# Field step: time step and field folded into the products by ScalarE, which also clips from PSUM; border-row products as four row tiles

## The chip, the cores and the metric

The kernel runs on one core of one Trainium2 chip. The metric is the device time of one execution in microseconds (us). The engines named here are TensorE (PE in the rows, PEld for its weight loads), VectorE (DVE), ScalarE (ACT), GpSimd (POOL) and SyncE (SP, which issues most of the DMAs; "SPq" and "ACTq" mark DMA issues of SP and ScalarE).

## What is computed

The program is a chain of four layers. The change lies in the first of them, the field step on 16 fields of 512 x 512 float32; the three that follow (a transformer block, an expert adapter, a rotation) are not touched.

```python
def _L0_cond_ref(f, A_grid, B_grid, dt):
    # _grad, _grad2: central first and second differences along an axis,
    # with one-sided formulas of 3 and 4 points in the first and last row or column
    Af = A_grid[None] * f[:, None]
    Bf = B_grid[None] * f[:, None]
    gradv_Af = _grad(Af[:, 0], 1) + _grad(Af[:, 1], 2)
    gradvv_Bf = _grad2(Bf[:, 0], 1) + _grad2(Bf[:, 1], 2) + _grad(_grad(Bf[:, 2], 2), 1) + _grad(_grad(Bf[:, 2], 1), 2)
    df = -gradv_Af + gradvv_Bf * 0.5
    f_new = f + df * dt[:, None, None]
    return jnp.maximum(f_new, 0.0)
```

## The kernel before

`field_step` holds a field as 128 partitions x 4 row blocks x 512 columns, 2048 numbers in each partition, 1 MB. It walks over 16 samples, and every buffer of a sample exists twice (index `u = n % 2`). The order of the work is written out by hand: each engine has its own program, and semaphores join them.

VectorE multiplies the field by the grids. L198 to L202 give `flow` (the part that is differenced along the rows with the first-difference matrix), L203 gives `b0f` (second difference along the rows). L206 to L210 give the three "sides" `after_f`, `before_f` and `centre_f`, which hold the differences along the columns. L190, inside the helper `finish`, takes the finished sum of the sample before out of PSUM, multiplies it by half the time step and adds the field. `link` marks an instruction on a semaphore and waits for it, so that the next one on VectorE sees its result.

TensorE (`term`, L140) adds six terms for each sample into four PSUM banks, one for each row block: `slope` on `flow`, `curve` on `b0f`, `edge` on `rim`, and the identity `eye` on each of the three sides. A term is four products, which stand as eight passes in the trace. `rim` holds the border rows of neighbouring row blocks, on 12 partitions.

SP loads the constants and the first two fields. Then, for each sample in this order, it waits for `flow_ready` and issues two copies of three rows each into `rim` (L124, L125), waits for `b0f_ready` and issues two more (L127, L128), waits until `finish` of the sample before has read its field, and issues the load of the next field (L106). ScalarE clips the result (Relu, L218) and issues its store (L220). When all is stored, the next stage begins (`prepare`, from L277).

The diff touches `field_step` and the constant `edge_rows`.

Of the kernel before, what the change touches and what calls it, by code (L numbers as in the profile page):

```python
# [21 lines left out]
ALU = mybir.AluOpType  # L22
ACT = mybir.ActivationFunctionType

P = 128
# [4 lines left out]
TB = S // P  # L30
# [46 lines left out]
def field_step(nc, x, A_grid, B_grid, dt, slope_blocks, curve_blocks, edge_rows, edge_coefs, x1):  # L77
# [3 lines left out]
    with ExitStack() as ctx:  # L81
        sb = lambda name, shape, t=F32: ctx.enter_context(nc.sbuf_tensor(name, shape, t))
        sem = lambda name: ctx.enter_context(nc.semaphore(name))
        a0, a1, b0, b1, b2 = (sb(f"grid_{n}", [P, TB, D]) for n in ("a0", "a1", "b0", "b1", "b2"))
        after, before, centre = (sb(f"grid_{n}", [P, TB, D]) for n in ("after", "before", "centre"))
        field, total, flow, b0f, after_f, before_f, centre_f = (
            [sb(f"{n}{u}", [P, TB, D]) for u in range(2)] for n in ("field", "total", "flow", "b0f", "after_f", "before_f", "centre_f"))
        b2f, a0f = sb("b2f", [P, TB, D]), sb("a0f", [P, TB, D])
        slope, curve, edge = sb("slope_sb", [P, TB, P]), sb("curve_sb", [P, TB, P]), sb("edge_sb", [P, TB, P])
        eye = sb("eye", [P, P])  # L90
        rim = [sb(f"rim{u}", [P, D]) for u in range(2)]
        half_dt, coefs = sb("half_dt", [P, B]), sb("coefs", [P, 2, 2, 4])
        ends, flow_ends = sb("ends", [P, TB, 2, 4]), sb("flow_ends", [P, TB, 2, 4])
        ends_f, flow_ends_f = sb("ends_f", [P, TB, 2, 4]), sb("flow_ends_f", [P, TB, 2, 4])
        sums = [ctx.enter_context(nc.psum_tensor(f"sums{u}", [P, TB, D], F32)) for u in range(2)]
        consts_in, grids_in, bands_in, dve_step, cleared = (sem(n) for n in ("consts_in", "grids_in", "bands_in", "dve_step", "cleared"))
        field_in, rim_in, stored = ([sem(f"{n}{u}") for u in range(2)] for n in ("field_in", "rim_in", "stored"))
        flow_ready, b0f_ready, sides_ready, summed, finished, clipped = (
            sem(n) for n in ("flow_ready", "b0f_ready", "sides_ready", "summed", "finished", "clipped"))

        with nc.Block() as block:

            @block.sync
            def _(sp):
                rows = lambda t: t.rearrange("(t p) c -> p t c", p=P)
                load_field = lambda n: sp.dma_start(field[n % 2][:], rows(x[n])).then_inc(field_in[n % 2], 16)  # L106
                load_field(0)
                for dst, src in ((b2, B_grid[2]), (a0, A_grid[0]), (a1, A_grid[1]), (b1, B_grid[1]), (b0, B_grid[0])):
                    sp.dma_start(dst[:], rows(src)).then_inc(grids_in, 16)
                sp.dma_start(coefs[:], edge_coefs.partition_broadcast(P)).then_inc(consts_in, 16)  # L110
                sp.dma_start(half_dt[:], dt.partition_broadcast(P)).then_inc(consts_in, 16)
                for dst, src in ((slope, slope_blocks), (curve, curve_blocks), (edge, edge_rows)):
                    sp.dma_start(dst[:, 0:TB, :].rearrange("p t c -> p (t c)"), src[:, 0:TB * P]).then_inc(bands_in, 16)
                sp.dma_start(eye[:], edge_rows[:, TB * P:TB * P + P]).then_inc(bands_in, 16)
                load_field(1)
                for n in range(B):
                    u = n % 2
                    if n < 2:
                        sp.wait_ge(cleared, 1)
                    else:  # L120

                        sp.wait_ge(summed, n - 1)
                    sp.wait_ge(flow_ready, n + 1)
                    sp.dma_start(rim[u][0:3, :], flow[u][P - 1:P, 0:3, :]).then_inc(rim_in[u], 16)  # L124
                    sp.dma_start(rim[u][3:6, :], flow[u][0:1, 1:4, :]).then_inc(rim_in[u], 16)  # L125
                    sp.wait_ge(b0f_ready, n + 1)
                    sp.dma_start(rim[u][6:9, :], b0f[u][P - 1:P, 0:3, :]).then_inc(rim_in[u], 16)  # L127
                    sp.dma_start(rim[u][9:12, :], b0f[u][0:1, 1:4, :]).then_inc(rim_in[u], 16)  # L128
                    if n >= 1 and n + 1 < B:

                        sp.wait_ge(finished, n)
                        load_field(n + 1)

            @block.tensor
            def _(t):
# [7 lines left out]
                for n in range(B):  # L143
                    u = n % 2
                    if n >= 2:
                        t.wait_ge(finished, n - 1)
# [4 lines left out]
                    t.wait_ge(rim_in[u], 64 * (n // 2 + 1))  # L151
                    term(u, lambda q: edge[:, q, :], lambda q: rim[u][:])
# [6 lines left out]
            def _(pool):  # L159
                for u in range(2):  # L160
# [6 lines left out]
            def _(v):  # L167
# [5 lines left out]
                v.wait_ge(consts_in, 32)  # L173
                v.wait_ge(grids_in, 16 * 5)
                link.mark(v.tensor_scalar(half_dt[:], half_dt[:], 0.5, None, ALU.mult))
                link(v.tensor_scalar(b2[:], b2[:], 0.5, None, ALU.mult))
                link.mark(v.tensor_tensor(flow_ends[:], ends_of(b2), coef(0), ALU.mult))
                link.mark(v.tensor_tensor(ends[:], ends_of(b1), coef(1), ALU.mult))
                link(v.tensor_tensor(ends_f[:], ends_of(a1), coef(0), ALU.mult))
                link.mark(v.tensor_tensor(ends[:], ends[:], ends_f[:], ALU.subtract))  # L180
                link.mark(v.tensor_tensor(after[:], b1[:], a1[:], ALU.subtract))
                link.mark(v.tensor_tensor(before[:], b1[:], a1[:], ALU.add))
                link(v.tensor_scalar(centre[:], b1[:], -2.0, None, ALU.mult))

                def finish(n):
                    u = n % 2
                    v.wait_ge(summed, n + 1)
                    if n >= 2:
                        v.wait_ge(stored[u], 16 * (n // 2))
                    v.scalar_tensor_tensor(total[u][:], sums[u][:], half_dt[:, n:n + 1], field[u][:], ALU.mult, ALU.add).then_inc(finished, 1)  # L190

                inner = lambda t: t[:, :, 1:D - 1]
                for n in range(B):
                    u = n % 2
                    f = field[u]
                    v.wait_ge(field_in[u], 16 * (n // 2 + 1))
                    link.mark(v.tensor_tensor(flow_ends_f[:], flow_ends[:], ends_of(f), ALU.mult))
# [1117 lines left out]
```

## Time and profile before

| | us |
|---|---|
| median of 3 runs | 4777.39 (4770.36 to 4782.34) |
| span of the profiled execution, first to last instruction | 4771.2 |
| TensorE busy in it | 4186.0 (88%) |
| VectorE busy | 2611.2 (55%) |
| ScalarE busy | 2466.4 (52%) |
| VectorE's first field sample starts | 27.8 |
| next stage begins | 377.7 |

The profiled execution is one execution; its span lies inside the range of the three timed runs. Shares over the whole span mix the field step with the long layers behind it, so the views that count are those cut to the first 400 us. Times inside the trace are counted from the first instruction.

### The profile page before, as it was taken

The page shows a single profiled execution, that of the slowest core. Times are in us where ns is not written, and L with a number is a line of the kernel's source. Part 1 is how long each engine was busy: PE and PEld are TensorE (multiplying, and loading weights), DVE is VectorE, ACT ScalarE, POOL GpSimd, SP SyncE. Part 2 cuts the span into 40 slices and gives each one's busy share as a digit, 9 for nine tenths or more (in the row PEclk, how much of TensorE's full clock was granted, in tenths as well). Part 3 has the DMA queues.
Part 4 walks back from the last instruction along what each step waited for, and adds up shares of the span by engine and source line. Part 5 has one row for each costly group of instructions (what it writes and reads, how often), then busy time and mean ns, then how long its engine had stood idle before and what let it go on. Part 6 is the DMA issues. An engine that isn't in the chain of part 4 may idle for free.

```text
span 4771.2 us, 70346 instructions
## 1 busy us (share of the span) xinstructions
PE 4186.0 (88%) x25480; PEld 3020.1 (63%) x25720; DVE 2611.2 (55%) x5784; ACT 2466.4 (52%) x4664; POOL 1289.7 (27%) x653
## 2 busy tenths in 40 slices
PE   6994898989889888988889898988889898988887
PEld 3442676766667676766667676766667676766665
DVE  8993546364554546364554546364555536464553
ACT  0001746456473746456473746456473746556472
POOL 0001141423223141423323141423324141423313
PEclk9996999999999999999999999999999999999998
DMA  3224636455363636445363636455363636445361
GB/s 123 107 98 139 186 126 200 135 151 166 110 194 107 186 126 199 135 144 173 110 189 111 186 126 200 135 147 165 106 195 113 182 130 183 145 129 183 98 185 45
DMA packets 530310, 700.10 MB, mean 147 GB/s; under 512 B 45216, under 2 KB 250832, under 8 KB 529968
## 3 DMA queue, kind: packets, MB, share of 16 engines
q1 hardware_dynamic: 512560, 660.98, 45.4%
q10 hardware_dynamic: 16896, 33.56, 1.8%
q8 instruction: 209, 3.42, 0.3%
q14 instruction: 133, 1.09, 0.1%
q0 software_dynamic: 512, 1.05, 0.1%
HBM read 527.20 MB, written 33.62 MB: 118 GB/s over the span
## 4 chain that ended last, share of the span: by engine, by line
PE 56%; DVE 11%; SPq 7%; ACT 6%; issue 5%; DMA 3%; POOL 3%; another core or an unknown queue 0%; POOLq 0%; DVEq 0%; ACTq 0%
PE bank L840 34%; SPq L535 6%; PE bank L921 5%; PE bank L885 5%; PE bank L909 4%; PE bank L944 4%; PE bank L910 2%; DVE prob L1099 2%; DMA stack<-parts 2%; DVE parts L1174 2%; DMA V<-in_L_cond_W 1%; ACT probT L713 1%; ACT prob L692 1%; DVE parts L1084 1%; PE bank L849 1%
## 5 line engine op out<-in xcount | busy, mean ns | idle before, releaser
L619 POOL TENSOR_TENSOR w<-w_raw,w 128x1024 fp32r<-128x1024 f32 x240 | 580.6, 2419 | 2033.8 <-ACT w L683 1902.3
L692 ACT ACTIVATE prob<-prob,low 128x512 f32<-128x512 f32 x1024 | 736.7, 719 | 166.0 <-DVE low L1099 166.0
L1174 DVE TENSOR_TENSOR parts<-gel,parts 128x512 fp32r<-128x512 f32 x256 | 261.5, 1021 | 893.6 <-ACT parts L808 893.6
L713 ACT ACTIVATE probT<-bank 128x512 f32<-128x512 f32 x1024 | 608.3, 594 | 244.3 <-PE bank L921 229.5
L921 PE MATMUL bank<-ident,prob 128*128 128x128 f32 x4096 | 638.7, 280 | 96.4 <-ACT probT L713 67.9
L1099 DVE CUSTOM_DVE_ANT_0 prob<-bank,prob 128x512 f32<-128x512 f32 x1024 | 696.8, 681 | 0.0
L921 PEld LDWEIGHTS bank<-ident,prob 128*128 128x128 f32 x4096 | 500.9, 144 | 204.3 <-issue 77.2
L909 PE MATMUL bank<-stack 128*128 128x512 f32 x1024 | 485.2, 476 | 101.1 <-DMA stack<-parts 54.5
L1098 DVE COPY fence<-cur 128x1 f32<-128x1 f32 x1024 | 155.7, 152 | 664.4 <-PE bank L910 325.7
L619 POOL TENSOR_TENSOR stack<-V,stack 128x1024 fp32r<-128x1024 f32 x144 | 352.0, 2446 | 597.3 <-ACT stack L683 593.4
L840 PE MATMUL bank<-xT,stack 128*128 128x512 f32 x1920 | 490.1, 404 | 24.9 <-DVE xT L1070 13.9
L885 PE MATMUL bank<-xT,w 128*128 128x512 f32 x1152 | 419.5, 466 | 59.0 <-POOL w L619 59.0
L840 PEld LDWEIGHTS bank<-xT,stack 128*128 128x128 f32 x1920 | 360.0, 191 | 140.2 <-DVE xT L1070 34.1
L804 ACT ACTIVATE gel<-bank,b_col 128x512 f32<-128x512 f32 x256 | 176.1, 688 | 505.7 <-PE bank L840 505.7
L840 PE MATMUL bank<-xT,w 128*128 128x512 f32 x1536 | 379.7, 396 | 0.0
L683 ACT ACTIVATE w<-w_raw 128x1024 fp32r<-128x1024 f32 x240 | 253.9, 1058 | 242.3 <-PE bank L840 219.7
L840 PE MATMUL bank<-w,parts 128*128 128x512 f32 x1536 | 372.2, 393 | 6.3 <-DVE parts L1174 6.3
L840 PE MATMUL bank<-stack,parts 128*128 128x512 f32 x1536 | 373.6, 392 | 0.0
L840 PE MATMUL bank<-w,xT 128*128 128x512 f32 x1536 | 369.5, 398 | 1.8
L840 PEld LDWEIGHTS bank<-w,parts 128*128 128x128 f32 x1536 | 287.2, 188 | 77.4 <-DVE parts L1174 13.3
L840 PEld LDWEIGHTS bank<-w,xT 128*128 128x128 f32 x1536 | 286.2, 188 | 78.6 <-DVE xT L1110 8.8
L840 PEld LDWEIGHTS bank<-xT,w 128*128 128x128 f32 x1536 | 288.3, 188 | 68.5
(174 smaller groups left out, 5809.9 us busy)
## 6 DMA issues: line engine op xcount, KB each, us to landing
prob<-in_fside_Bx16xSxS SPq DMA_DIRECT2D x512, 512.0 KB, 4.9
stack<-parts SPq DMA_DIRECT2D x1024, 128.0 KB, 2.4
V<-in_L_cond_W SPq DMA_DIRECT2D x256, 256.0 KB, 3.6
w_raw<-in_L_cond_W SPq DMA_DIRECT2D x256, 256.0 KB, 2.9
field<-in_x SPq DMA_DIRECT2D x16, 1024.0 KB, 5.4
x<-total ACTq DMA_DIRECT2D x16, 1024.0 KB, 5.9
xin<-x SPq DMA_DIRECT2D x16, 1024.0 KB, 5.6
w_raw<-in_L_cond_Wv SPq DMA_DIRECT2D x64, 256.0 KB, 2.8
```

Source lines behind the costliest of these rows:

```text
L535: sp.dma_start(stack[g % 2][DH * quad:DH * (quad + 1), j, :, :].bitcast(F32), parts[DH * j:DH * (j + 1), q:q + step + 1:step, :].bitcast(F ...
L619: pool.tensor_tensor(w[s][:, 1, :], w_raw[s], w[s][:, 0, :].bitcast(F32), ALU.subtract).then_inc(w_lo[s], 1)
L683: act.activation(w[s][:, 0, :], w_raw[s], ACT.Copy).then_inc(w_hi[s], 1)
L692: act.activation(prob[:, i, :], prob[:, i, :], ACT.Exp, bias=low[:, i:i + 1], scale=-1.0, accum_out=total[:, g % 2, i:i + 1]).then_inc(exp ...
L713: act.activation(probT[:, i % 8, :], turned[e % 2][:], ACT.Copy).then_inc(turned_copied[e % 2], 1)
L840: mm = t.matmul(dst, stat(hs, k), mov(hm, k), start=start and n == 0, stop=stop and n == count - 1)
L885: mm = t.matmul(proj[c][:], weight(0, hs)[:, KB * c + k, :], xT[hm][:, k, :], start=n == 0, stop=n == len(QK_TERMS) - 1)
L909: t.matmul(score[i % 2][:], stack[g % 2][:, j, 0, q * P:(q + 1) * P], stack[g % 2][:, j, 1, :], start=True, stop=False)
L921: mm = t.transpose(turned[e % 2][:, k * P:(k + 1) * P], prob[:, i, k * P:(k + 1) * P], ident[:])
L944: mm = t.matmul(context[g % 2][DH * j:DH * (j + 1), q * P:(q + 1) * P], V[:, k, P * g + DH * j:P * g + DH * (j + 1)], probT[:, HG * (q % 2 ...
L1099: v.tensor_tensor_reduce(prob[:, i, :], score[i % 2][:], prob[:, i, :], -1.0, MIN_START, ALU.add, ALU.min, low[:, i:i + 1]).then_inc(score ...
L1174: v.tensor_tensor(parts[:, 2 * (f % 2) + 1, :], gel[:, f % 2, :], parts[:, 2 * (f % 2), :].bitcast(F32), ALU.subtract).then_inc(g_lo, 1)
```

## The change

ScalarE prepares each sample with two passes: `scaled` is the field times half the time step, and `centre_f` is `centre` times half the time step plus one. VectorE forms its products from `scaled`, and multiplies `centre_f` by the unscaled field, so that the sum in PSUM is already the new field. `finish` (L190) is gone. ScalarE clips straight out of PSUM, and TensorE waits for that (`clipped`) instead of `finished`.

The border rows move: each row block has its own group of 32 partitions in `rim` with up to four rows in it, and its edge product uses those 32 rows of the array alone (`tile_position`). The four copies of three rows become twelve copies of one row on SP's queue. The load of the next field still stands behind them and now waits for `sides_ready` of the sample before. `half_dt` is loaded first of all; ScalarE starts when the constants are done (`halved`). `product` takes the place of `b2f` and `a0f`, with one more wait between its uses.

```diff
@@ block.sync
+                sp.dma_start(half_dt[:], dt.partition_broadcast(P)).then_inc(consts_in, 16)
                 load_field(0)
...
-                sp.dma_start(half_dt[:], dt.partition_broadcast(P)).then_inc(consts_in, 16)
...
+                    def rim_rows(t, of, down):
+                        for q in range(TB - 1):
+                            to, at = (q + 1, q) if down else (q, q + 1)
+                            row = P - 1 if down else 0
+                            sp.dma_start(rim[u][DH * to + t:DH * to + t + 1, :], of[u][row:row + 1, at, :]).then_inc(rim_in[u], 16)
+
                     sp.wait_ge(flow_ready, n + 1)
-                    sp.dma_start(rim[u][0:3, :], flow[u][P - 1:P, 0:3, :]).then_inc(rim_in[u], 16)
-                    sp.dma_start(rim[u][3:6, :], flow[u][0:1, 1:4, :]).then_inc(rim_in[u], 16)
+                    rim_rows(0, flow, True)
+                    rim_rows(1, flow, False)
                     sp.wait_ge(b0f_ready, n + 1)
-                    sp.dma_start(rim[u][6:9, :], b0f[u][P - 1:P, 0:3, :]).then_inc(rim_in[u], 16)
-                    sp.dma_start(rim[u][9:12, :], b0f[u][0:1, 1:4, :]).then_inc(rim_in[u], 16)
+                    rim_rows(2, b0f, True)
+                    rim_rows(3, b0f, False)
                     if n >= 1 and n + 1 < B:
 
-                        sp.wait_ge(finished, n)
+                        sp.wait_ge(sides_ready, n)
                         load_field(n + 1)
@@ block.tensor
                     if n >= 2:
-                        t.wait_ge(finished, n - 1)
+                        t.wait_ge(clipped, n - 1)
...
-                    t.wait_ge(rim_in[u], 64 * (n // 2 + 1))
-                    term(u, lambda q: edge[:, q, :], lambda q: rim[u][:])
+                    t.wait_ge(rim_in[u], 16 * 4 * (TB - 1) * (n // 2 + 1))
+                    for q in range(TB):
+                        t.matmul(sums[u][:, q, :], edge[DH * q:DH * q + DH, :], rim[u][DH * q:DH * q + DH, :], start=False, stop=False,
+                                 tile_position=(DH * q, 0))
@@ block.vector
-                    v.scalar_tensor_tensor(total[u][:], sums[u][:], half_dt[:, n:n + 1], field[u][:], ALU.mult, ALU.add).then_inc(finished, 1)
...
-                    v.wait_ge(field_in[u], 16 * (n // 2 + 1))
...
+                    v.wait_ge(scaled_ready, 2 * n + 1)
+                    link.mark(v.tensor_tensor(flow_ends_f[:], flow_ends[:], ends_of(fs), ALU.mult))
+                    link(v.tensor_tensor(product[:], b2[:], fs[:], ALU.mult))
                     link.mark(v.tensor_reduce(tips_of(flow[u]), flow_ends_f[:], mybir.AxisListType.X, ALU.add))
-                    link.mark(v.tensor_tensor(inner(flow[u]), b2f[:, :, 2:D], b2f[:, :, 0:D - 2], ALU.subtract))
...
+                    link(v.tensor_tensor(inner(flow[u]), product[:, :, 2:D], product[:, :, 0:D - 2], ALU.subtract))
+                    link(v.tensor_tensor(product[:], a0[:], fs[:], ALU.mult))
+                    v.tensor_tensor(flow[u][:], flow[u][:], product[:], ALU.subtract).then_inc(flow_ready, 1)
+                    v.tensor_tensor(b0f[u][:], b0[:], fs[:], ALU.mult).then_inc(b0f_ready, 1)
...
+                    v.wait_ge(scaled_ready, 2 * n + 2)
+                    link(v.tensor_tensor(inner(centre_f[u]), inner(centre_f[u]), inner(f), ALU.mult))
                     if n:
-                        finish(n - 1)
...
+                        v.wait_ge(sides_ready, n)
+                    link(v.tensor_reduce(tips[:], ends_f[:], mybir.AxisListType.X, ALU.add))
+                    v.tensor_tensor(tips_of(centre_f[u]), tips[:], tips_of(f), ALU.add).then_inc(sides_ready, 1)
@@ block.scalar
+                def scale(n):
+                    u = n % 2
+                    act.wait_ge(field_in[u], 16 * (n // 2 + 1))
+                    if n >= 2:
+
+                        act.wait_ge(sides_ready, n - 1)
+                    act.activation(scaled[u][:], field[u][:], ACT.Copy, scale=half_dt[:, n:n + 1]).then_inc(scaled_ready, 1)
+                    if n >= 2:
+
+                        act.wait_ge(summed, n - 1)
+                    act.activation(centre_f[u][:], centre[:], ACT.Identity, bias=one[:, 0:1], scale=half_dt[:, n:n + 1]).then_inc(scaled_ready, 1)
+
+                act.wait_ge(cleared, 1)
+                act.wait_ge(halved, 2)
+                for n in range(2):
+                    scale(n)
                 for n in range(B):
                     u = n % 2
-                    act.wait_ge(finished, n + 1)
-                    act.activation(total[u][:], total[u][:], ACT.Relu).then_inc(clipped, 1)
+                    act.wait_ge(summed, n + 1)
+                    if n >= 2:
+                        act.wait_ge(stored[u], 16 * (n // 2))
+                    act.activation(total[u][:], sums[u][:], ACT.Relu).then_inc(clipped, 1)
                     act.wait_ge(clipped, n + 1)
                     act.dma_start(x1[n].rearrange("(t p) c -> p t c", p=P), total[u][:]).then_inc(stored[u], 16)
+                    if n + 2 < B:
+                        scale(n + 2)
```

## Rows read from the trace of the kernel before

**Rows 1.** The page's first line.

```profile
span 4771.2 us, 70346 instructions
```

**Rows 2.** Timeline, first two samples and next stage: start, duration, engine, line, operation.

```profile
27.82 0.19 DVE L197 TENSOR_TENSOR flow_ends_f<-flow_ends,field 128x32 f32<-128x32 f32 x1
...
46.18 0.18 DVE L197 TENSOR_TENSOR flow_ends_f<-flow_ends,field 128x32 f32<-128x32 f32 x1
...
377.69 0.35 SPq L277 DMA_DIRECT2D ident<-in_identity  x1
```

**Rows 3.** Windows: length; busy PE, PEld, DVE, ACT, POOL; clock; DMA share; GB/s.

```profile
100.00:348.00 248.00, 248.00 (x579) 109.91 (x578) 246.75 (x157) 22.94 (x12) 0.00 (x0) 1.00 0.29 103
```

**Rows 4.** Waits from 60 to 360 us: total, times, longest.

```profile
DVE total L190 <- PE sums L140: 1.9, 1, 1.9
```

**Rows 5.** Timeline of VectorE, one sample.

```profile
109.96 0.18 DVE L197 TENSOR_TENSOR flow_ends_f<-flow_ends,field 128x32 f32<-128x32 f32 x1
...
112.48 2.27 DVE L200 TENSOR_TENSOR flow<-b2f 128x2040 f32<-128x2040 f32 x1
114.67 2.28 DVE L201 TENSOR_TENSOR a0f<-grid_a,field 128x2048 f32<-128x2048 f32 x1
116.99 2.29 DVE L202 TENSOR_TENSOR flow<-flow,a0f 128x2048 f32<-128x2048 f32 x1
...
121.40 2.35 DVE L190 SCALAR_TENSOR_TENSOR total<-sums,half_dt,field 128x2048 f32<-128x2048 f32 x1
123.66 0.18 DVE L206 TENSOR_TENSOR ends_f<-ends,field 128x32 f32<-128x32 f32 x1
...
130.56 0.18 DVE L197 TENSOR_TENSOR flow_ends_f<-flow_ends,field 128x32 f32<-128x32 f32 x1
```

**Rows 6.** Timeline of TensorE, first terms of the first sample.

```profile
37.30 5.08 PE L140 MATMUL sums<-flow,slope_sb 128*128 128x512 f32 x8 [37.30 <-DVE flow L202]
42.22 3.60 PE L140 MATMUL sums<-b0f,curve_sb 128*128 128x512 f32 x8
45.65 3.60 PE L140 MATMUL sums<-rim,edge_sb 128*128 128x512 f32 x8
```

**Rows 7.** Timeline of SP's DMA issues, the same sample as rows 5.

```profile
119.36 0.69 SPq L124 DMA_DIRECT2D rim<-flow  x1
...
121.51 0.65 SPq L127 DMA_DIRECT2D rim<-b0f  x1
122.20 0.65 SPq L128 DMA_DIRECT2D rim<-b0f  x1
123.77 0.37 SPq L106 DMA_DIRECT2D field<-in_x  x1
```

**Rows 8.** The page's DMA issues: count, size, median us from issue to landing.

```profile
stack<-parts SPq DMA_DIRECT2D x1024, 128.0 KB, 2.4
...
field<-in_x SPq DMA_DIRECT2D x16, 1024.0 KB, 5.4
```

**Rows 9.** Timeline of ScalarE, the last sample's clip and store.

```profile
370.97 1.91 ACT L218 ACTIVATE total<-total 128x2048 f32<-128x2048 f32 x1 [18.62 <-DVE total L190]
372.91 0.37 ACTq L220 DMA_DIRECT2D x<-total  x1
```

**Rows 10.** The tile `rim`: ns of an issue, least, median and most.

```profile
L124 SPq DMA_DIRECT2D rim<-flow x16: 657/687/864, 37.2 to 346.0; - x16
```

**Rows 11.** Timeline of SP, issues of other shapes in later stages.

```profile
398.46 0.43 SPq L514 DMA_DIRECT2D b_row<-in_L_cond_b  x1
...
418.63 0.32 SPq L291 DMA_DIRECT2D ada_rows<-prob  x1
...
452.34 10.73 SPq L535 DMA_DIRECT2D stack<-parts  x16
```

**Rows 12.** Timeline of TensorE, a pause in a later stage.

```profile
465.43 1.17 PE L885 MATMUL bank<-xT,w 128*128 128x512 f32 x4 [3.22 <-POOL w L619]
```

**Rows 13.** Window behind that pause, columns as in rows 3.

```profile
466.80:470.20 3.40, 3.40 (x10) 2.33 (x9) 1.14 (x5) 0.81 (x2) 0.00 (x0) 0.50 0.53 162
```

More of the change, by code:

```diff
@@ L83, in field_step @@
         sem = lambda name: ctx.enter_context(nc.semaphore(name))
[L84 to L89, printed above, removed]
+        a0, after, b0, centre, b2 = (sb(f"grid_{n}", [P, TB, D]) for n in ("a0", "a1", "b0", "b1", "b2"))
+        before = sb("grid_before", [P, TB, D])
+        field, scaled, total, flow, b0f, after_f, before_f, centre_f = (
+            [sb(f"{n}{u}", [P, TB, D]) for u in range(2)]
+            for n in ("field", "scaled", "total", "flow", "b0f", "after_f", "before_f", "centre_f"))
+        product = sb("product", [P, TB, D])
+        slope, curve, edge = sb("slope_sb", [P, TB, P]), sb("curve_sb", [P, TB, P]), sb("edge_sb", [P, P])
         eye = sb("eye", [P, P])
@@ L97, in field_step @@
         field_in, rim_in, stored = ([sem(f"{n}{u}") for u in range(2)] for n in ("field_in", "rim_in", "stored"))
-        flow_ready, b0f_ready, sides_ready, summed, finished, clipped = (
-            sem(n) for n in ("flow_ready", "b0f_ready", "sides_ready", "summed", "finished", "clipped"))
+        halved, scaled_ready, flow_ready, b0f_ready, sides_ready, summed, clipped = (
+            sem(n) for n in ("halved", "scaled_ready", "flow_ready", "b0f_ready", "sides_ready", "summed", "clipped"))
         with nc.Block() as block:
@@ L159, in _ @@
             def _(pool):
+                pool.memset(one[:], 1.0)
                 for u in range(2):
@@ L194, in _ @@
                     u = n % 2
-                    f = field[u]
-                    v.wait_ge(field_in[u], 16 * (n // 2 + 1))
-                    link.mark(v.tensor_tensor(flow_ends_f[:], flow_ends[:], ends_of(f), ALU.mult))
-                    link(v.tensor_tensor(b2f[:], b2[:], f[:], ALU.mult))
+                    f, fs = field[u], scaled[u]
+                    v.wait_ge(scaled_ready, 2 * n + 1)
+                    link.mark(v.tensor_tensor(flow_ends_f[:], flow_ends[:], ends_of(fs), ALU.mult))
@@ L199, in _ @@
+                    link(v.tensor_tensor(product[:], b2[:], fs[:], ALU.mult))
                     link.mark(v.tensor_reduce(tips_of(flow[u]), flow_ends_f[:], mybir.AxisListType.X, ALU.add))
-                    link.mark(v.tensor_tensor(inner(flow[u]), b2f[:, :, 2:D], b2f[:, :, 0:D - 2], ALU.subtract))
-                    link(v.tensor_tensor(a0f[:], a0[:], f[:], ALU.mult))
-                    v.tensor_tensor(flow[u][:], flow[u][:], a0f[:], ALU.subtract).then_inc(flow_ready, 1)
-                    v.tensor_tensor(b0f[u][:], b0[:], f[:], ALU.mult).then_inc(b0f_ready, 1)
@@ L204, in _ @@
-                    if n:
-                        finish(n - 1)
-                    link.mark(v.tensor_tensor(ends_f[:], ends[:], ends_of(f), ALU.mult))
-                    link.mark(v.tensor_tensor(inner(after_f[u]), after[:, :, 2:D], f[:, :, 2:D], ALU.mult))
-                    link.mark(v.tensor_tensor(inner(before_f[u]), before[:, :, 0:D - 2], f[:, :, 0:D - 2], ALU.mult))
-                    link(v.tensor_tensor(inner(centre_f[u]), inner(centre), inner(f), ALU.mult))
-                    v.tensor_reduce(tips_of(centre_f[u]), ends_f[:], mybir.AxisListType.X, ALU.add).then_inc(sides_ready, 1)
@@ new lines, in _ @@
+                    link.mark(v.tensor_tensor(inner(after_f[u]), after[:, :, 2:D], fs[:, :, 2:D], ALU.mult))
+                    link.mark(v.tensor_tensor(inner(before_f[u]), before[:, :, 0:D - 2], fs[:, :, 0:D - 2], ALU.mult))
+                    v.wait_ge(scaled_ready, 2 * n + 2)
+                    link(v.tensor_tensor(inner(centre_f[u]), inner(centre_f[u]), inner(f), ALU.mult))
+                    if n:
+                        v.wait_ge(sides_ready, n)
+                    link(v.tensor_reduce(tips[:], ends_f[:], mybir.AxisListType.X, ALU.add))
```

38 lines of the change are left out of this document (18 added, 20 removed).

## Prediction

> **What bounds the kernel now.** I read the page's head for the span, 4771.2 us [rows 1], then asked where the field step lies: VectorE starts its first sample at 27.82 us and the next stage begins at 377.69 us [rows 2], so the diff touches the first 378 us alone. The stages after it are untouched code and can only be shifted as a block. What matters is therefore the time at which the next stage begins.
>
> Inside the field step I looked at the busy time of each engine over a window of whole samples: in 248 us TensorE is busy 248.00 and VectorE 246.75, ScalarE 22.94, at the full granted clock [rows 3]. Two engines are full at once. The waits say which one holds the other: in the whole stage VectorE waits for TensorE once, 1.9 us, at the first sample [rows 4]. The timeline of one VectorE sample shows a period of 20.60 us, from 109.96 to 130.56: eight passes over 128x2048 at steps of about 2.2 to 2.3 us, one pass at L190 that reads PSUM and costs a step of 2.26, and small ones [rows 5]. TensorE: six terms, 3.43 us each from start to start [rows 6], 20.6 as well. So both must shrink before the stage can.
>
> Third, the transfers. SP issues four rim copies and then the load of the next field; the load starts 13.81 us after the sample's VectorE start (123.77 against 109.96) [rows 5, 7], lands 5.4 us later [rows 8], at 19.2, and VectorE wants it at 20.6. The load has 1.4 us to spare. This third chain is nearly as long as the two full engines, and no waiting row points at it.
>
> **The change, part by part.** *VectorE.* L190 goes (a step of 2.26). The products now read a field that ScalarE has scaled. One sync is added behind L200, whose step becomes the 2.31 of a synced pass instead of 2.19, +0.12; the last reduction is followed by one more small instruction, about +0.2 with its sync [rows 5]. Sample 0 of before has no L190 in it and takes 18.36 us (27.82 to 46.18) [rows 2], so a sample becomes 18.36 + 0.32 = 18.7 us.
>
> *TensorE.* Five terms stay, 17.2 us. The edge term of 3.43 becomes four products on 32 rows each. No row tile stands in the trace; its bounds are 0.86 (four at once, 2 of the 8 passes of [rows 6]) and 3.43 (one after another). I take 0.86; a sample is 18.0 us, at most 20.6.
>
> *ScalarE.* Per sample three passes instead of one. A 128x2048 pass takes 1.91, and the store is issued 1.94 after its start [rows 9]; 3 x 1.94 = 5.8 of some 20 us. It has room, but one of the passes, the scaled field, now stands between the landing of a field and the first VectorE instruction of the sample: +1.96 with hand-off on a path that was direct.
>
> *The rim copies, on SP's queue.* Four copies of three rows become twelve copies of one row. Issues stand 0.69 us apart in a pair (122.20 against 121.51) [rows 7]. Is that the price of a single row? No copy of one row from SBUF to SBUF is in the trace. The rows nearest to it: rim copies of three rows at 0.65 to 0.86 [rows 7, 10], and 16 copies of 128 KB from SBUF to SBUF in 10.73, 0.67 each [rows 11], so the size hardly enters. Loads from DRAM are the other side: 0.43 [rows 11]. Bounds 0.45 and 0.86; I take 0.69, since both kinds of SBUF-to-SBUF row agree.
>
> What is queued behind them is the load of the next field. Its wait is relaxed (it asks for the sides of the sample before, done long ago), but in SP's order it stands behind all twelve copies. Taken from the VectorE start D of a sample: the first copy goes at D + 9.40 now (119.36 against 109.96) [rows 5, 7], and at 9.52 with the added sync. Six flow copies end their issue at 13.7; b0f is ready at 11.67 (its first copy goes at 121.51 now, D + 11.55, [rows 5, 7], and 0.12 for the sync), so the other six follow without a gap: 9.52 + 12 x 0.69 = 17.8, and the load goes at 17.85. It lands 5.4 later [rows 8], at 23.25. Then ScalarE's pass and two hand-offs, 2.0: VectorE starts the next sample at D + 25.25.
>
> That is the new period, because nothing breaks the ring: the load of n+1 waits for the rim issue of n, which waits for the flow of n, which waits for the field of n. 25.25 is above VectorE's 18.7 and TensorE's 18.0 (or 20.6), so what both engines save falls into idle time, and the period goes up from 20.60 by 4.65.
>
> One rule of the Trainium skill speaks against this reading. The page DMA: Bandwidth & Descriptors, section Issuing engines are not separate DMA queues, calls the time a sequencer takes to initiate a DMA usually small relative to the DMA itself. Here one rim issue is 0.69 us against 5.4 us for the field load, so for one copy the trace agrees, and for twelve in a row (8.3 us) it does not.
>
> **The sum.** *Start.* The constants are loaded in another order, but the same bytes are in front of the same VectorE passes; ScalarE's two first passes are new, and the first stands in front: sample 0 starts at 27.82 + 2.05 = 29.9. Sample 1: its field was loaded at the start, so D1 = 29.9 + 18.7 = 48.6. *Loop.* Fields 2 to 15 are loaded inside it: 14 periods, D15 = 48.6 + 14 x 25.25 = 402.1. *End.* The last rim copy is issued at D15 + 17.1; small copies land in about 2 us (128 KB: 2.4 [rows 8]), so D15 + 19.1; the sides are there at 18.7. Edge 0.86, three terms 10.3, ScalarE 1.94, then the store: before, the next stage begins 4.78 after its issue (372.91 to 377.69) [rows 2, 9]. Together 37.0; the next stage begins at 439.1 instead of 377.69, **+61.4 us**.
>
> The profiled span of 4771.2 thus becomes 4832.6. The three runs shown have a median of 4777.39, 6.2 above that span, which I take to lie around it; the forecast is 4777.4 + 61.4 = **4839 us**, slower by 1.3%.
>
> **Bounds of the unknown costs.** An issue of 0.45: the load goes at D + 15.0, period 22.4, the end 35.8 (rims in before the sides): 48.6 + 14 x 22.4 + 35.8 = 398, +20, 4797. An issue of 0.86: period 27.3, end 39, +92, 4870; of the 16 copies of that line one took that, half took at most 0.687 [rows 10], so I stop a little below. Edge one after another: +2.6 at the very end, otherwise under the idle time of TensorE.
>
> **Rivals.** *Cheap single rows (ends on the other side).* If one row costs SP next to nothing, say 0.05, the load goes at b0f_ready, D + 11.7 + 0.3, and the field is usable at D + 19.4. The period is 19.4: 48.6 + 14 x 19.4 + 35.8 = 356, -22 us, **4756**, faster by 0.5%. It decides below 0.25 us an issue, where D + 11.7 + 6 x 0.25 + 7.4 meets 20.6. The shortest issue on SP that I found is one of 0.32, from SBUF to DRAM [rows 11]; the rim copies stand at 0.65 and up [rows 7, 10]. Against it also: even with free rows the load has to wait for b0f, so VectorE's 18.7 cannot be reached. Chance 4%. By the Trainium skill's sentence above (DMA: Bandwidth & Descriptors, section Issuing engines are not separate DMA queues) it would come out this way.
>
> *Issues priced as loads from DRAM*, 0.37 to 0.55: 4787 to 4815, chance 9%; below 0.41 the kernel is within 0.3%.
>
> *TensorE's clock.* TensorE gets two pauses a sample: between the end of the b0f term (D + 9.5 + 6.9 = 16.4) and the rims (19.1), and from the end of a sample (D + 30.3) to the next flow (D + 34.8). Pauses of this size have lowered the clock: after one of 3.22 us the granted clock was 0.50 for 3.4 us in which TensorE worked throughout [rows 12, 13], and the first term of the kernel, from rest, was busy 5.08 instead of 3.60 [rows 6]. Twice 1.7 lost makes a sample 21.4, still under 25.25, and costs only the last sample's share, 2 to 4 us. If TensorE lost more than 7.2 a sample it would set the period; at 1.2 GHz throughout a sample is 36 us, +152 on top, 4990. Against it: it comes back to 2.4 GHz in continuous work, here within the first term. I give 5% to a period set this way, of 26 to 28, 4850 to 4880.
>
> *Row tiles that don't run side by side*: TensorE stays at 20.6 a sample, hidden under 25.25; 4842. This lies inside my forecast: its price is paid only if the load were early.
>
> **How the numbers follow.** Forecast, the load behind twelve issues at 0.6 to 0.8 each: 82%, 4820 to 4852. DRAM-like issues 9%, clock 5%, cheap rows 4%. The range of 80% takes in the lower bound's 4797 and, above, the clock at the end and issues up to 0.8: 4797 to 4862. About 0.3% (14 us) is what a measurement of this kernel can tell from no change: faster 0.04, same 0.04, slower 0.92.
>
> **What would show it.** In the profile after: VectorE idle some 6.5 us before the first product of each sample from the third on, released by ScalarE's scaling pass, that by the field's landing; SP's queue with twelve rim issues at 0.69 without a gap and the field load right behind; a period of 25.3 us; TensorE no longer full; next stage beginning near 439. Wrong would be: rim issues under 0.4, a load that goes before D + 15, or VectorE waiting on something else than the scaled field. If the period is 20.6 again and TensorE is full, the row tiles ran one after another and the load was early.

## The result and the profile after

The changed kernel takes 4839.65 us (median of 4 runs, 4833.71 to 4842.2) against 4779.04 of the kernel before in the same comparison: 1.0129 times as long, 95% interval 1.0115 to 1.0143, so 60.6 us slower. Its profiled execution has a span of 4840.0 us.

The timeline of the changed kernel (start, duration, engine, line, operation; in brackets idle time and who ended it) shows the start and, further on, one turn of the loop and its end:

```profile
27.33 1.23 DVE L197 TENSOR_SCALAR grid_b<-grid_b 128x2048 f32<-128x2048 f32 x1
...
28.63 1.28 ACT L229 ACT_TABLE_LOAD   x1 [28.63 <-DVE grid_b L197]
29.93 2.00 ACT L229 ACTIVATE scaled<-field,half_dt 128x2048 f32<-128x2048 f32 x1
...
31.96 0.19 DVE L204 TENSOR_TENSOR flow_ends_f<-flow_ends,scaled 128x32 f32<-128x32 f32 x1 [3.40 <-ACT scaled L229]
...
50.64 0.19 DVE L204 TENSOR_TENSOR flow_ends_f<-flow_ends,scaled 128x32 f32<-128x32 f32 x1
...
101.80 0.19 DVE L204 TENSOR_TENSOR flow_ends_f<-flow_ends,scaled 128x32 f32<-128x32 f32 x1 [7.04 <-ACT scaled L229]
...
111.33 3.67 SPq L132 DMA_DIRECT2D rim<-flow  x6
115.05 3.75 SPq L132 DMA_DIRECT2D rim<-b0f  x6
118.84 0.58 SPq L109 DMA_DIRECT2D field<-in_x  x1
...
124.42 2.00 ACT L229 ACTIVATE scaled<-field,half_dt 128x2048 f32<-128x2048 f32 x1 [15.59 <-DMA field<-in_x]
...
126.46 0.19 DVE L204 TENSOR_TENSOR flow_ends_f<-flow_ends,scaled 128x32 f32<-128x32 f32 x1 [5.89 <-ACT scaled L229]
...
401.14 0.19 DVE L204 TENSOR_TENSOR flow_ends_f<-flow_ends,scaled 128x32 f32<-128x32 f32 x1 [5.84 <-ACT scaled L229]
...
438.89 0.35 SPq L305 DMA_DIRECT2D ident<-in_identity  x1
```

Read one turn from the bottom up: VectorE starts at 126.46 because the scaled field is ready; ScalarE's pass starts at 124.42 because the field has landed; its load is issued at 118.84, right behind twelve rim issues that began at 111.33, 9.53 us after VectorE's start of the sample at 101.80. In [rows 5, 7] the load had 1.4 us to spare; here VectorE waits 5.9 for it. The next stage begins at 438.89 instead of 377.69 [rows 2], 61.2 us later.

The longest waits of the changed kernel from 100 to 400 us (total, times, longest). VectorE, which waited once for 1.9 us before [rows 4], waits here in every sample, for the scaling pass:

```profile
ACT scaled L229 <- DMA field<-in_x: 199.0, 13, 16.2
PEld sums L151 <- issue: 173.1, 454, 5.4
DVE flow_ends_f L204 <- ACT scaled L229: 75.3, 12, 7.0
PE sums L151 <- DVE flow L209: 46.2, 12, 4.6
```

The same stretch in the windows view (columns as in [rows 3]):

```profile
100.00:400.00 300.00, 245.85 (x579) 100.99 (x578) 223.21 (x156) 71.04 (x37) 0.00 (x0) 0.92 0.26 85
```

Both engines that were full now stand idle, TensorE for 54 us of 300 and VectorE for 77. The work was made shorter and the loop longer.

What lies behind the field step is not changed, but its length differs from one execution to the next: span less start of the next stage is 4401.1 here, 4393.5 in the profile before, and 4383.7 to 4403.5 in the runs below. The effect of an edit is therefore read from the period and from the start of the next stage, and the total beside it.

### The profile page after: what moved, and what is told of

It reads as the page before. It is cut to its first block, busy times and chain, and to the rows that moved or that the text cites. A ratio compares the mean times of both kernels' runs of the same rounds, so it can differ in the third digit from the quotient of the medians.

```text
span 4840.0 us, 70776 instructions
## 1 busy us (share of the span) xinstructions
PE 4210.2 (87%) x25720; PEld 3016.3 (62%) x25720; DVE 2581.1 (53%) x5784; ACT 2530.3 (52%) x4696; POOL 1291.3 (27%) x654
## 4 chain that ended last, share of the span: by engine, by line
PE 57%; DVE 10%; SPq 6%; ACT 6%; issue 5%; DMA 3%; POOL 3%; POOLq 0%; DVEq 0%; ACTq 0%
PE bank L868 33%; SPq L563 6%; PE bank L949 5%; PE bank L913 5%; PE bank L972 4%; PE bank L937 4%; PE bank L938 3%; DMA stack<-parts 2%; DVE parts L1202 1%; DVE prob L1127 1%; DMA V<-in_L_cond_W 1%; ACT probT L741 1%; ACT prob L720 1%; POOL stack L647 1%; PE bank L877 1%
## 5 line engine op out<-in xcount | busy, mean ns | idle before, releaser
L938 PE MATMUL bank<-mask_add,mask_eye 128*128 128x512 bf16 x1024 | 417.4, 408 | 0.0
L868 PE MATMUL bank<-xT,w 128*128 128x512 f32 x1536 | 379.7, 396 | 0.0
```

The source lines that it names most:

```text
L868: mm = t.matmul(dst, stat(hs, k), mov(hm, k), start=start and n == 0, stop=stop and n == count - 1)
L938: t.matmul(score[i % 2][:], mask_eye[:], mask_add[:, q, :], start=False, stop=True).then_inc(score_full, 1)
```

## The experiments

Theory: the period is a ring, flow, twelve issues, field load, scaling pass, next flow. Rivals: TensorE's pauses and lower clock set it; ScalarE's three passes set it; the row tiles or the bytes do. The period is the mean of twelve, from VectorE's start of the third sample to that of the fifteenth. Period and next stage come from one profiled execution of each kernel. The times come from several comparisons, in which the kernel before had medians of 4776.4 to 4784.3, so it is the ratios that compare.

| kernel | period | next stage | time | ratio to before (95%) |
|---|---|---|---|---|
| before | 20.6 | 377.7 | 4779.0 | |
| changed | 25.0 | 438.9 | 4839.7 | 1.0129 (1.0115 to 1.0143) |
| load ahead of the rim copies | 18.7 | 350.9 | 4748.4 | 0.9944 (0.9927 to 0.9961) |
| four copies of three rows | 21.2 | 384.9 | 4781.8 | 1.0012 (1.0001 to 1.0022) |
| six more copies | 29.5 | 508.1 | 4910.7 | 1.0279 (1.0262 to 1.0296) |
| folding alone | 20.6 | 380.7 | 4772.6 | 0.9992 (0.9978 to 1.0006) |
| tiles and twelve copies alone | 24.8 | 437.1 | 4834.1 | 1.0120 (1.0101 to 1.0139) |
| folding alone, load ahead | 20.5 | 379.7 | 4777.8 | 1.0004 (0.9994 to 1.0015) |
| load ahead, three rows, early table | 18.7 | 347.1 | 4743.6 | 0.9935 (0.9915 to 0.9955) |
| stores issued by GpSimd | 25.3 | 442.8 | 4839.7 | 1.0136 (1.0119 to 1.0153) |
| three rows, late store | 20.4 | 372.3 | 4775.6 | 0.9984 (0.9972 to 0.9996) |
| changed, late store | 24.8 | 434.2 | 4835.3 | 1.0113 (1.0096 to 1.0130) |

**The load ahead of the rim copies.** Nothing else is moved.

```diff
                 for n in range(B):
                     u = n % 2
+                    if n >= 1 and n + 1 < B:
+                        sp.wait_ge(sides_ready, n)
+                        load_field(n + 1)
...
                     rim_rows(3, b0f, False)
-                    if n >= 1 and n + 1 < B:
-                        sp.wait_ge(sides_ready, n)
-                        load_field(n + 1)
```

> The changed kernel with one thing moved: the load of the next field is issued at the start of a sample, ahead of the twelve rim copies, under the same wait. Theory (the period is a ring: flow, twelve issues, field load, scaling pass): the ring opens, VectorE's 18.7 us a sample sets the period, the next stage begins at 50.6 + 14 x 18.7 + 37.5 = 350 instead of 439, time 4840 - 89 = about 4751. Rival (TensorE's pauses and its lower clock set the period, about 25 us): nothing in TensorE's order changes, so the next stage begins at 430 to 440. Rival (three ScalarE passes in a row set it): the passes stay, so a period of 22 or more, next stage at 396 or later.

Timeline of SP's issues and the start of the next stage in this run:

```profile
125.56 0.37 SPq L109 DMA_DIRECT2D field<-in_x  x1
134.98 3.66 SPq L135 DMA_DIRECT2D rim<-flow  x6
138.68 4.85 SPq L135 DMA_DIRECT2D rim<-b0f  x6
144.25 0.38 SPq L109 DMA_DIRECT2D field<-in_x  x1
...
350.94 0.35 SPq L304 DMA_DIRECT2D ident<-in_identity  x1
```

Its windows view from 100 to 320 us:

```profile
100.00:320.00 220.00, 217.94 (x569) 92.15 (x567) 217.93 (x154) 70.39 (x36) 0.00 (x0) 1.00 0.33 111
```

The ring opens, the period falls to VectorE's own 18.68, and next stage and time come out as expected (350 and 4751). TensorE is 99% busy at the full clock with the same products in the same order, and ScalarE does the same three passes: the two rivals that make them the cause fall. This version is faster than both kernels.

**Six more copies of one row**, into rim rows whose weights are zero.

```diff
                     rim_rows(3, b0f, False)
+                    rim_rows(4, flow, True)
+                    rim_rows(5, flow, False)
...
-                    t.wait_ge(rim_in[u], 16 * 4 * (TB - 1) * (n // 2 + 1))
+                    t.wait_ge(rim_in[u], 16 * 6 * (TB - 1) * (n // 2 + 1))
```

> The changed kernel with six more copies of one row a sample, into rim rows whose weights are zero. Theory: six issues of 0.62 stand in front of the load, period 25.04 + 3.7 = 28.75, next stage at 439 + 14 x 3.7 + 3.7 = 494, time about 4895. Rival (issues are hidden, TensorE or ScalarE sets the period): no change or only the end moves, 439 to 443.

```profile
118.86 4.77 SPq L132 DMA_DIRECT2D rim<-flow  x6
123.68 3.74 SPq L132 DMA_DIRECT2D rim<-b0f  x6
127.47 3.75 SPq L132 DMA_DIRECT2D rim<-flow  x6
131.26 0.58 SPq L109 DMA_DIRECT2D field<-in_x  x1
```

These rows of the timeline show the load behind eighteen issues. The period rises by 4.4 us, the next stage moves by 69 where 55 was expected. Six issues without a disturbance take 3.75 to 3.8; the rest is in issues that are longer than the usual 0.59, as in the first row (4.77 for six). The direction is shown, and the six issues at their undisturbed price make 3.8 of the 4.4; the size expected was 0.7 a period too small.

**Four copies of three rows**, onto partitions 32 apart, in the layout of the changed kernel.

```diff
-                        for q in range(TB - 1):
...
-                            sp.dma_start(rim[u][DH * to + t:DH * to + t + 1, :], of[u][row:row + 1, at, :]).then_inc(rim_in[u], 16)
+                        to, at, row = (DH, 0, P - 1) if down else (0, 1, 0)
+                        last = to + DH * (TB - 2) + t + 1
+                        sp.dma_start(rim[u][to + t:last:DH, :], of[u][row:row + 1, at:at + TB - 1, :]).then_inc(rim_in[u], 16)
...
-                    t.wait_ge(rim_in[u], 16 * 4 * (TB - 1) * (n // 2 + 1))
+                    t.wait_ge(rim_in[u], 16 * 4 * (n // 2 + 1))
```

> The changed kernel with the same rim layout and row tiles, but the rows copied as four copies of three rows (onto partitions 32 apart) and not as twelve of one. Theory: the load goes at D + 13.05 (two issues of 0.69 behind b0f, as before the change) and not at D + 17.0; period 13.05 + 5.5 + 2.1 = 20.65, next stage at 50.6 + 14 x 20.65 + 35.8 = 375.5, time about 4776, the same as before the change within 0.3%. Rival (bytes or row tiles, not the number of issues): nothing changes, 439 and 4840.

With the same bytes and the same tiles the next stage begins at 384.9, so 54 of the 61.2 us are gone: the number of issues is the cause, the other rival falls. But the period is 21.2 and not 20.65. The timeline, with the store of ScalarE at 125.93 just ahead:

```profile
125.93 0.37 ACTq L245 DMA_DIRECT2D x<-total  x1
...
126.35 1.93 SPq L131 DMA_DIRECT2D rim<-b0f  x2
128.32 0.73 SPq L109 DMA_DIRECT2D field<-in_x  x1
...
137.22 0.19 DVE L203 TENSOR_TENSOR flow_ends_f<-flow_ends,scaled 128x32 f32<-128x32 f32 x1 [3.78 <-ACT scaled L228]
```

Two issues take 1.93 instead of 1.34, and from the load's issue to VectorE 8.9 us pass instead of 7.6. I had left the store out of this sum. So the next run takes it away from there.

**Four copies of three rows and a late store**: the store of a sample stands behind the scaling passes of the next field in ScalarE's program, and so is issued only when that field has landed.

```diff
-                    act.wait_ge(clipped, n + 1)
-                    act.dma_start(x1[n].rearrange("(t p) c -> p t c", p=P), total[u][:]).then_inc(stored[u], 16)
                     if n + 2 < B:
                         scale(n + 2)
+                    act.wait_ge(clipped, n + 1)
+                    act.dma_start(x1[n].rearrange("(t p) c -> p t c", p=P), total[u][:]).then_inc(stored[u], 16)
```

> The four copies of three rows, load behind them, and the store of a sample issued only after the scaling passes of the next field, so that it runs when neither rim copies nor the field load are under way. The run with four copies had a period of 21.2 and not 20.65, and its field loads landed in 6.0 us and not 5.4. If the store beside them was the cause: no issue over 0.7, landing 5.4 to 5.5, period 20.65, next stage at 375 to 377 instead of 384.9. If not: 384 to 386 as without it.

Time from the issue of a field load to its landing (least, median, most; the most is a load at the start), here:

```profile
DMA to landing us min/median/max: 5.0/5.3/10.5
```

and with the store beside it, in the run before:

```profile
DMA to landing us min/median/max: 5.1/6.0/10.5
```

The period is 20.4 and the next stage begins at 372.3, 12.6 earlier, a little better than expected. No issue is prolonged inside the loop; one of 1.23 us is left, in the last sample, whose store has no field to wait for and is issued 1.5 us ahead of it. The store beside the rim copies and the load was the cause.

**The folding alone**, border rows as before, with the weights of the edge term in the layout of before.

```diff
-                    rim_rows(0, flow, True)
-                    rim_rows(1, flow, False)
+                    sp.dma_start(rim[u][0:3, :], flow[u][P - 1:P, 0:3, :]).then_inc(rim_in[u], 16)
+                    sp.dma_start(rim[u][3:6, :], flow[u][0:1, 1:4, :]).then_inc(rim_in[u], 16)
...
-                    for q in range(TB):
-                        t.matmul(sums[u][:, q, :], edge[DH * q:DH * q + DH, :], rim[u][DH * q:DH * q + DH, :], start=False, stop=False,
-                                 tile_position=(DH * q, 0))
+                    term(u, lambda q: edge[:, q, :], lambda q: rim[u][:])
```

> One part of the change alone: the folding by ScalarE, with the border rows as before (four copies of three rows, the edge term on all 128 rows). Theory: VectorE's saving is there (18.7 a sample) but the ring with four copies and the scaling pass is 20.65 and TensorE's six terms are 20.6, so the period stays at 20.6 to 20.7 and the next stage begins at 50.6 + 14 x 20.65 + 37 = 377, time 4776 to 4780, the same as before the change. Rival (the folding itself is what costs): 4800 or more.

Windows from 100 to 320 us:

```profile
100.00:320.00 220.00, 220.00 (x514) 97.46 (x513) 198.50 (x140) 64.51 (x33) 0.00 (x0) 1.00 0.30 107
```

As expected: TensorE is full at 20.6, VectorE idle a tenth of the time, and the time is that of before. But twelve times from 100 to 400 us, 21.5 us in all, VectorE waits for a scaling pass that waited for its field: the ring is as long as TensorE's sample here, and this run alone does not tell which of the two holds the period.

**The folding alone with the load ahead.** The edits of the load ahead and of the folding alone, together.

> The folding alone, border rows as before, with the field load ahead of the rim copies. Theory: the ring is open, but TensorE's six terms take 20.6 a sample and set the period; next stage at 377 to 381, time 4772 to 4780, the same as before the change. Against the run with the load ahead and row tiles (18.68 a sample, 4748) this gives the worth of the row tiles once nothing else is in the way: 14 x 1.9 = 27 us. Rival (the row tiles are worth nothing): 351 and 4748.

```profile
100.00:320.00 220.00, 220.00 (x514) 97.33 (x513) 198.07 (x141) 64.53 (x33) 0.00 (x0) 1.00 0.32 106
```

Here the ring is open, TensorE is full again and holds the period by itself, and the next stage begins at 379.7. Against the run with load ahead and row tiles that is 28.8 us: the row tiles are worth what 14 x 1.9 = 27 said, but only where the ring is open.

**Tiles and twelve copies alone**, in the kernel before: `finish`, the unscaled products and one ScalarE pass stay; the weights of the edge term take the new layout.

```diff
-                    sp.dma_start(rim[u][0:3, :], flow[u][P - 1:P, 0:3, :]).then_inc(rim_in[u], 16)
-                    sp.dma_start(rim[u][3:6, :], flow[u][0:1, 1:4, :]).then_inc(rim_in[u], 16)
+                    rim_rows(0, flow, True)
+                    rim_rows(1, flow, False)
...
-                    term(u, lambda q: edge[:, q, :], lambda q: rim[u][:])
+                    for q in range(TB):
+                        t.matmul(sums[u][:, q, :], edge[DH * q:DH * q + DH, :], rim[u][DH * q:DH * q + DH, :], start=False, stop=False,
+                                 tile_position=(DH * q, 0))
```

> The other part of the change alone: the kernel before with the twelve copies of one row and the row tiles; VectorE still multiplies the unscaled field and takes the sum out of PSUM. Theory: the ring is there without the scaling pass: load at D + 9.4 + 12 x 0.62 = 16.9, landing 5.5, period 22.4 instead of 20.6; next stage at 46.2 + 14 x 22.4 + 40 = 400, time about 4800, slower by 0.5%. Rival (the twelve copies cost only together with the folding, or the shorter edge term gives time back): 4777 or less.

The direction is right, the size is not: the next stage begins at 437.1 instead of 400. The timeline of this run, for a sample that VectorE started at 94.81, and the load of another one, which comes 3.2 us behind its store and not 1.1:

```profile
110.58 0.41 ACTq L229 DMA_DIRECT2D x<-total  x1
...
111.71 1.38 SPq L106 DMA_DIRECT2D field<-in_x  x1
...
119.81 0.19 DVE L206 TENSOR_TENSOR flow_ends_f<-flow_ends,field 128x32 f32<-128x32 f32 x1 [4.30 <-DMA field<-in_x]
...
213.54 0.59 SPq L106 DMA_DIRECT2D field<-in_x  x1
219.08 0.19 DVE L206 TENSOR_TENSOR flow_ends_f<-flow_ends,field 128x32 f32<-128x32 f32 x1 [3.84 <-DMA field<-in_x]
```

and the landing of its field loads:

```profile
DMA to landing us min/median/max: 5.4/7.8/9.8
```

The load goes at D + 16.9, where I had put it. It lands 7.8 us later in the middle, not 5.5, and 2.3 x 14 = 32 us is most of the 37 that were missing. That the store is to blame is shown by an edit for the run with three rows. Here the loads themselves speak for it: twelve of the fourteen in the loop were issued 0.9 to 1.9 us behind a store and landed in 7.2 to 8.1 us, the other two were issued 3.1 and 3.2 us behind one and landed in 5.8 and 5.5. Some 0.8 of the 2.3 us is the load's own issue, 1.38 instead of 0.59 in the rows above; the rest is a longer transfer. By what means the store lengthens either is open. In the changed kernel, with its early clip, the store is issued 10 us before the load (108.87 and 118.84) and the load lands in 5.5, which about pays for the scaling pass that the folding adds: 25.0 against 24.8.

**Load ahead, three rows, early table load.** The edits of the load ahead and of the four copies of three rows, and one small ScalarE instruction ahead of its first wait. The lines of that instruction:

```diff
                 act.wait_ge(cleared, 1)
+                act.activation(warmed[:], one[:, 0:1], ACT.Identity)
                 act.wait_ge(halved, 2)
```

> The load ahead, the rim rows as four copies of three, and one small ScalarE instruction ahead of its first wait, so that the table load of 1.28 us is done early. Theory: VectorE's 18.7 still sets the period; the first sample starts 1.3 earlier, and TensorE no longer waits for rims, which shortens the end by up to 2; next stage at 347 to 349, time 4744 to 4747. Rival (the twelve issues still cost something inside the loop with the load ahead): period below 18.6 and next stage under 340.

```profile
347.09 0.35 SPq L304 DMA_DIRECT2D ident<-in_identity  x1
```

The first sample starts at 30.76 instead of 32.03, the period stays at 18.68, and the next stage begins 3.9 us earlier than with the load ahead alone. So with the load ahead the twelve issues cost nothing inside the loop. They do cost something behind it: from VectorE's last start to the next stage 38.7 us pass with twelve issues and 36.1 here. This is the fastest version, 4743.6 us, 0.9935 of before; its interval overlaps that of the load ahead alone.

**Stores issued by GpSimd, and the changed kernel with a late store.** Single rim issues take far longer than the others: in the changed kernel ten of them, in nine samples, take 0.84 to 1.50 us. Seven are issued 1.1 to 2.3 us behind a store's issue. The other three, in samples 3, 8 and 16, are issued 3.8 to 4.3 us behind one, so not right behind it, as the expectation below has it. The two lines of the tile `rim` in the changed kernel (ns of an issue, least, median, most):

```profile
L132 SPq DMA_DIRECT2D rim<-flow x96: 497/589/1503, 41.5 to 414.4; - x96
L132 SPq DMA_DIRECT2D rim<-b0f x96: 502/589/1436, 45.3 to 418.2; - x96
```

> The changed kernel with the stores issued by GpSimd instead of ScalarE. In the changed kernel single rim issues on SP take up to 1.5 us instead of 0.59, each time right behind a store issue on ScalarE's queue. If that store issue is the cause: no long rim issue is left, every period is 24.65 (mean 25.04 with the long ones), next stage at 433 to 434, some 5 us earlier. If it is not: long issues stay, 439.

The first edit moves the store to GpSimd's queue, behind the same clip. Timeline:

```profile
135.73 0.75 POOL L184 DMA_DIRECT2D x<-total  x1 [25.41 <-ACT total L250]
...
137.15 1.35 SPq L132 DMA_DIRECT2D rim<-flow  x1
```

The long issue stays, 1.4 us behind the store's issue; there are thirteen of 0.8 us and more instead of ten, and the next stage does not come earlier (442.8). So ScalarE's queue is not what lengthens them. The second edit is that of the late store above, in the changed kernel.

> The changed kernel with the store issued after the scaling passes of the next field. In the changed kernel the store is issued 1 to 3 us ahead of the rim copies in many samples. If the store's issue lengthens rim issues behind it: no rim issue over 0.7, every period 24.65, next stage at 433 to 434 instead of 438.9, time 4834. If the long issues have another cause: they stay, and so does 439.

```profile
L132 SPq DMA_DIRECT2D rim<-flow x96: 497/589/1386, 41.6 to 410.4; - x96
L132 SPq DMA_DIRECT2D rim<-b0f x96: 497/589/592, 45.4 to 414.2; - x96
```

Timeline of sample 8 in this run, the store and the six flow issues, of which one takes 1.32 us:

```profile
197.60 0.37 ACTq L248 DMA_DIRECT2D x<-total  x1
209.15 4.39 SPq L132 DMA_DIRECT2D rim<-flow  x6
```

The next stage begins at 434.2, as expected. The period is 24.8 and not 24.65, and long issues are rare where none was expected: those of `b0f` are gone (the most is 592 ns), three of `flow` are left, of 0.96 to 1.39 us. A store that starts just before an SP issue can lengthen it, from either queue: the seven issues right behind a store are all normal once the store is moved. By what means is open. The three that are left stand in samples 3, 8 and 16 again, two of them 12.7 us behind the last store. In every run with twelve copies one flow issue of these three samples is long (with the load ahead 1.60, 1.33 and 1.39 us, 14 to 15 us behind a store). So there is a second cause, which goes with the place in the loop and not with the stores; what it is, no run here shows. In the total the late store is not clear of the changed kernel: 1.0113 and 1.0129, and the intervals overlap.

## Why the prediction was right, point by point

*Where the ring goes through.* Right, and shown: the chain of waits in the profile after is the one that was forecast, moving one link (the load) opens it, adding issues lengthens it, taking eight of twelve away closes the loss.

*The rim issue.* The mis-sized term. I took 0.69; a copy of one row is 0.589 busy and 0.63 apart, so twelve take 7.5 us where nothing disturbs them, not 8.3. The nearest copies in the trace before carried three rows each [rows 7, 10], and a copy of one row is cheaper by a tenth. Against it, ten issues in nine of the sixteen samples are prolonged, seven of them right behind a store's issue, which the sum left out. Together the period is 25.0 instead of 25.25: -3 us over 14 periods.

*Other links.* First rim issue at D + 9.53 (forecast 9.52), landing 5.6 (5.4; the tile's median is 5.5), scaling pass with hand-off 2.04 (2.0).

*VectorE's sample.* 50.64 - 31.96 = 18.68, forecast 18.7. In the loop it is idle 5.5 to 7.0 a sample, forecast 6.5.

*The start.* Wrong by 2.1: VectorE starts at 31.96, forecast 29.9. ScalarE's table load, done at 0.72 us in the kernel before, now stands behind the wait for the constants (28.63 in the first timeline) and costs 1.28; the constants themselves were used 0.65 later. I had counted the pass and not what ScalarE must do before its first pass. The run with the early instruction gave the 1.27 back.

*The end.* 37.75, forecast 37.0, and not by the path of the forecast, in which the edge term waits for the last rim copy until D + 19.1. Timeline of TensorE in the last sample, D = 401.14:

```profile
410.74 6.44 PE L151 MATMUL sums<-flow,slope_sb 128*128 128x512 f32 x8 [4.42 <-DVE flow L209]
417.01 3.60 PE L151 MATMUL sums<-b0f,curve_sb 128*128 128x512 f32 x8
420.54 1.14 PE L164 MATMUL sums<-rim,edge_sb 32*128 32x512 f32 x8
```

The last rim copy lands at D + 18.8, and TensorE comes to the edge term only at D + 19.4, since its flow term, behind a pause and at the lower clock (granted 0.50 from 410.7 to 415.5), is busy 6.44 instead of 3.60. That the two paths lie 0.3 apart is luck. The edge term adds 0.2, the three terms behind it with the hand-off to ScalarE 0.3.

*The sum.* 439.1 forecast, 438.89 measured. The errors are +2.1, -3 and +0.75 and cancel; the agreement within 1 us of the total is luck, the 61 us are not. Two figures beside the sum do not follow from its terms: issues of 0.8 give 4859 and not 4852, issues of 0.37 give 4784 and not 4787. Neither changes the forecast or the range.

*The edge term.* Timeline of TensorE in the changed kernel, behind a pause of 4.48:

```profile
111.40 5.92 PE L151 MATMUL sums<-flow,slope_sb 128*128 128x512 f32 x8 [4.48 <-DVE flow L209]
117.16 3.60 PE L151 MATMUL sums<-b0f,curve_sb 128*128 128x512 f32 x8
120.69 1.14 PE L164 MATMUL sums<-rim,edge_sb 32*128 32x512 f32 x8
121.76 3.70 PE L151 MATMUL sums<-after_f,eye 128*128 128x512 f32 x8
```

The edge term takes 1.07 from start to start instead of 3.43 [rows 6]: four row tiles do run side by side, 3.2 times as fast. The Trainium skill, page TensorE: Matmul & The Clock Gate, section Measured speedup vs the span model, gives 3.07 for four row tiles of 32 rows and 512 columns; the trace, with 3.2, is close to it.

*The clock.* Right in kind, with one long pause a sample where two were forecast. Windows of the changed kernel behind the pause of 4.48 us shown above:

```profile
111.40:115.80 4.40, 4.40 (x5) 1.81 (x6) 4.40 (x4) 0.00 (x0) 0.00 (x0) 0.50 0.29 100
117.00:120.60 3.60, 3.60 (x9) 1.33 (x7) 3.50 (x4) 0.00 (x0) 0.00 (x0) 1.00 0.30 12
```

The granted clock is 0.50, the lower level of 1.2 GHz, in the first and 1.00 in the second, and the term behind the pause is busy 5.92 instead of 3.60. This fills most of the pause that was forecast ahead of the rims: from 100 to 400 us TensorE waits 46.2 us in twelve times for `flow` and 7.9 us in six times for the rims. None of it sets the period: 9.53 to the first rim issue, 7.51 for the twelve, 5.58 to the landing and 2.04 to VectorE make up the 24.66 of the turn shown, with no term of TensorE in it. In the run with six more copies TensorE pauses more (busy 217 us of 300), and the period still grows by the issues.

*Cheap single rows.* Fell: a copy of one row takes 0.59 on SP, and twelve in front of the load take 7.5 us against 5.6 us from the load's issue to its landing. The Trainium skill's sentence on the sequencer's time being usually small relative to the DMA (DMA: Bandwidth & Descriptors, Issuing engines are not separate DMA queues) speaks of one DMA and its own issue. Here that is 0.59 us of the 1.7 us from a rim copy's issue to its landing, a third, and 0.58 of 5.5 for the load. It does not price a train of issues in front of another DMA, and to set one rim issue against the load, as the prediction did, was no test of it.

## What to carry to other kernels

When an edit multiplies the DMA issues of a queue, look at what stands behind them in the queue's order before looking at the bytes: a prefetch that had 1.4 us to spare became the bound, and all that two full engines had saved went into waiting for it. Issue the load that the next round needs ahead of the small copies that this round needs, as soon as its buffer is free. And when two resources are equally full, an edit to either shows its worth only with the other chains opened: the folding alone gave nothing, the tiles with their twelve copies cost 1.2%, and both together gave 0.6% once the load was moved. The tiles alone with the load ahead were not run, so for them this is argued, from VectorE's 20.6 us a sample [rows 5].

## What the runs showed that I had not expected

An SP issue that follows the issue of a store by 1 to 2.5 us can take up to 1.4 us instead of 0.59, whether ScalarE or GpSimd issued the store. A field load of 1 MB issued 0.9 to 1.9 us behind a store of 1 MB lands in 7.8 us in the middle, and in 5.3 to 5.5 with no store near. The order matters: in the kernel before, each store is issued 1.95 us behind the load, and the load still lands in 5.4 in the middle while the store takes 5.9, against 4.3 in the changed kernel. So where a store falls in the period is worth up to 2.4 us a turn. And one copy of one row is not much cheaper to issue than a copy of three, 0.59 against 0.65: the price is the instruction's and hardly the row's.
